# Weight splitting moved into the second phase, and scores on four row strips

### Which function is being tuned?

```python
x = x + tanh(g_xattn[0]) * xattn(layernorm(x), ctx)      # x, ctx: 16 x 256 x 256, f32
x = x + tanh(g_ffn[0]) * ffn(layernorm(x))

def xattn(query, ctx):                                   # 16 heads of 16
    q, k, v = query @ W_Q, ctx @ W_K, ctx @ W_V          # per head
    q, k = xpos(q), xpos(k, downscale=True)              # rotary, with scales
    sim = einsum('bhnd,bhsd->bhns', q, k) * decay_mask   # causal, gamma_h ** distance
    ret = einsum('bhns,bhsd->bhnd', sim, v)
    ret = (ret - mean(ret)) / sqrt(var(ret) + 1e-5)      # per head
    return ret * silu(query @ g_w.T + g_b) @ out_w.T + out_b

def ffn(x):                                              # D 256, F 512, 8 experts, top 2
    top2 of softmax(x @ Wg), normalised, as weights cw
    moe = sum_e cw_e * gelu(x @ Wu[e]) @ Wd[e]
    return gelu(x @ W1) @ W2 + moe
```

### What does the change do?

1. Of the 36 weight units only the first 11 (all of the shared expert and part of the routed ones) are still split in the first phase. The other 25 are loaded, copied by ScalarE and subtracted by VectorE in the second phase, one a step, beside the shared expert's tiles; the units are stored in another order (two up and two down for each expert). A unit's load is issued 12 steps and its split 6 steps ahead of the position in the pipeline; the first six loads are issued at the head of the phase, the seventh after the pad rows have been written. The output's first 12 tiles, stored in one go before, are now stored one a step. SyncE's loop is unrolled.
2. A score round writes four row strips to four PSUM banks (two strips of two banks before). Two of the four are halves of the banks that also take the transposes, so these wait for ScalarE's copy of the last scores.
3. The state product is issued one step later, at the head of the step, into the bank of the attention result; the product of state and queries is one full-height matmul for each half.
4. The zero-slotted keys have four slots in place of two, in the space of weight units that are not yet there.

```diff
-UP, DOWN = 0, 2 * (E + 1)
+UP, DOWN = 0, 2
+N1 = 11
+NW = NU - N1
...
-            KZ = s1("KZ", [P, 2, 2 * (D + 32)])
+            KZ = WFH[:, N1:N1 + 9, :].rearrange("p u n -> p (u n)").bitcast(F32).rearrange("p (a n) -> p a n", a=4)
...
-            bT = ps("bT", [P, 2 * KC, P], F32, c1)
+            bTQ = ps("bTQ", [P, 2, 2 * KC, P], F32, c1)
+            bT, bQT = bTQ[:, 0], bTQ[:, 1]
             bQK = ps("bQK", [P, 2 * D], F32, c1)
             bVG = ps("bVG", [P, 2 * D], F32, c1)
-            bQT = ps("bQT", [P, 2 * KC, P], F32, c1)
-            bS = [ps(f"bS{a}", [P, 4, P], F32, c1) for a in range(2)]
+            bSS = ps("bSS", [P, 2, 4, P], F32, c1)
+            bS = [bSS[:, a] for a in range(2)]
...
-            bSt = bQT[:, KC:2 * KC, :]
+            bSt = ret.rearrange("p (k n) -> p k n", k=KC)
+
+            bX = bTQ[:, :, :, :].rearrange("p b k n -> p (b k) n")[:, KC:3 * KC, :]
...
-                return KZ[:, t.slot(2), at:at + D]
+                return KZ[:, t.slot(4), at:at + D]
...
-            def pair(r, k):
-
-                return 4 * (k // 2) + 2 * r + k % 2
+            def strip_scores(r, j, a):
+
+                return bS[j][:, 2 * r + a, :] if j < 2 else bX[:, 2 * (j - 2) + a, :]
...
                 if s is None:
-                    return tile_of(LN1) + -after
+                    return None
                 s -= after
-                return Idx(s - FIRST) if 0 <= s - FIRST < NU else None
+                return Idx(s - FIRST) if 0 <= s - FIRST < N1 else None
...
                         pool.wait_ge(w_hi, u.at(1, 1))
+                        nc.gpsimd.tensor_tensor(WFL[:, bass.ds(u.at(1), 1), :].rearrange("p o n -> p (o n)"),
+                                                stage[:, u.slot(2), :],
+                                                WFH[:, bass.ds(u.at(1), 1), :].rearrange("p o n -> p (o n)"),
+                                                ALU.subtract).then_inc(w_lo, 1)
+
+                    t = tile_of(PROJ)
+                    if t is not None:
+                        pool.wait_ge(rots, t.at(1, 1))
+                        wait(pool, qt, t.at(1, -1))
                         c = tile_of(SCAT)
                         if c is not None:
                             pool.wait_ge(pos_done, c.at(1, 1))
                             pool.wait_ge(xn2_done, c.at(1, 1))
-                        nc.gpsimd.tensor_tensor(WFL[:, bass.ds(u.at(1), 1), :].rearrange("p o n -> p (o n)"),
-                                                stage[:, u.slot(2), :],
-                                                WFH[:, bass.ds(u.at(1), 1), :].rearrange("p o n -> p (o n)"),
-                                                ALU.subtract).then_inc(w_lo, 1)
-
-                    t = tile_of(PROJ)
-                    if t is not None:
-                        pool.wait_ge(rots, t.at(1, 1))
-                        wait(pool, qt, t.at(1, -1))
                         nc.gpsimd.tensor_tensor(QR[:, t.slot(2), :], QKC[:, 0:D], swp[:, 0:D], ALU.add)
                         wait(pool, kt, t.at(1, -1))
                         if t.c % 2 == 0:
-                            wait(pool, stated, t.per(2, 1))
+                            wait(pool, stated, t.per(2, 1, -1))
                         nc.gpsimd.tensor_tensor(keys(t), heads_of(QKC[:, D:2 * D]), heads_of(swp[:, D:2 * D]), ALU.add
                                                 ).then_inc(rotated, 1)
...
-                        if u is None:
+                        if tile_of(PROJ) is None:
...
-                        nc.scalar.activation(sim[:, 12:16, :], bS[1][:, :, :], ACT.Copy).then_inc(copied, 1)
+                        nc.scalar.activation(sim[:, 12:16, :], bX, ACT.Copy).then_inc(copied, 1)
...
-                    for a in range(2 - r):
-                        vec.tensor_tensor(sim[:, 8 * r + 4 * a:8 * r + 4 * a + 4, :], bS[a][:, :, :],
-                                          const("tri").unsqueeze(1).to_broadcast([P, 4, P]), ALU.mult
+                    tri = const("tri").unsqueeze(1)
+                    vec.tensor_tensor(sim[:, 8 * r:8 * r + 4, :].rearrange("p (b a) n -> p b a n", b=2),
+                                      bSS[:, :, 2 * r:2 * r + 2, :],
+                                      tri.unsqueeze(1).to_broadcast([P, 2, 2, P]), ALU.mult).then_inc(masked, 1)
+                    if r == 0:
+                        vec.tensor_tensor(sim[:, 4:8, :], bX, tri.to_broadcast([P, 4, P]), ALU.mult
                                           ).then_inc(masked, 1)
...
-                    if c is not None and c.c % 2 == 0:
-
-                        dve.wait_ge(stated, c.per(2, 1, 1))
-                        wait(dve, qs_done, c.per(2, 1))
+                    t = tile_of(PV)
+                    if t is not None and t.c % 2 == 0:
+
+                        dve.wait_ge(stated, t.per(2, 1, 1))
+                        wait(dve, qs_done, t.per(2, 1))
                         vec.tensor_tensor(S32[:, :, :].rearrange("p k n -> p (k n)"),
                                           bSt.rearrange("p k n -> p (k n)"), const("smask"), ALU.mult
                                           ).then_inc(sm_done, 1)
...
                     wait(pe, copied, t.at(1))
-                    for c in range(KC):
-                        for a, k_t in ((0, QT[:, KC + c, :]), (1, KO[:, c, :])):
-                            for j in range(2):
-                                q = slice(32 * (2 * r + j), 32 * (2 * r + j) + 32)
-                                z = mm(bS[j][:, 2 * c + a, :], k_t[q, :], QT[q, c, :], start=True, stop=True)
+                    for a, k_t in ((0, QT[:, KC + r, :]), (1, KO[:, r, :])):
+                        for j in range(4):
+                            q = slice(32 * j, 32 * j + 32)
+                            z = mm(strip_scores(r, j, a), k_t[q, :], QT[q, r, :], start=True, stop=True)
                     z.then_inc(scored, 1)
...
+                        wait(pe, copied, t.at(1, -2))
...
-                        if p.c % 2:
+                        if p.c % 2 == 0:
+
+                            pe.wait_ge(v_done, p.at(1, 1))
+                            for c in range(KC):
+                                for odd in range(2):
+                                    z = mm(bSt[:, c, :], zero_slotted(p, odd)[:, P * c:P * c + P],
+                                           V[:, p.slot(2), 4 * c:4 * c + 4, 0::3, :],
+                                           start=odd == 0, stop=odd == 1)
+                            z.then_inc(stated, 1)
+                        else:
                             pe.wait_ge(sm_done, p.per(2, 1, 1))
-                            for r in range(2):
-                                for c in range(KC):
-                                    z = mm(bRT[64 * c:64 * c + 64, r, :], S32[:, c, 64 * r:64 * r + 64], QT[:, c, :],
-                                           start=r == 0, stop=False)
+                            for c in range(KC):
+                                z = mm(bRT[:, c, :], S32[:, c, :], QT[:, c, :], start=c == 0, stop=False)
                             z.then_inc(qs_done, 1)
...
-                        wait(pe, sm_done, (w + 1).per(2, 1))
+                        wait(pe, copied, w.at(1))
...
                         pe.wait_ge(kt_out, w.at(1, 1))
-                        if w.c % 2 == 0:
-
-                            pe.wait_ge(v_done, w.at(1, 1))
-                            for c in range(KC):
-                                for odd in range(2):
-                                    z = mm(bSt[:, c, :], zero_slotted(w, odd)[:, P * c:P * c + P],
-                                           V[:, w.slot(2), 4 * c:4 * c + 4, 0::3, :],
-                                           start=odd == 0, stop=odd == 1)
-                            z.then_inc(stated, 1)
...
+                        if p.c % 2 == 0:
+                            pe.wait_ge(sm_done, p.per(2, 1, 1))
...
                                 for k in range(4):
-                                    g = pair(r, k)
+                                    g = 4 * r + k
                                     z = mm(bRT[32 * k:32 * k + 32, r, :],
                                            V[:, p.slot(2), g, 2 * a:2 * a + 2, :].rearrange("p a e -> p (a e)"),
-                                           sim[:, 8 * r + 4 * (k % 2) + 2 * (k // 2) + a, :],
+                                           sim[:, 8 * r + 2 * k + a, :],
                                            start=p.c % 2 == 0 and r == 0 and a == 0, stop=r == 1 and a == 1)
...
         with ExitStack() as c2:
             s2 = lambda name, shape, dt=F32: sb(name, shape, dt, c2)
...
             LOAD, XTR, UPS, HTR, DNS = 4, 2, 1, 0, -1
+            WLOAD, WPREP = 12, 6
             LOOPS = ((2, 10), (E0 + 5, E0 + 69))
-            STEPS = (-4, NP + 1)
-
-            def steps2(eng, step):
+            STEPS = (-6, NP + 1)
+
+            def steps2(eng, step, looped=True):
```

(75 more changed lines are left out.)

### What did one profiled run look like?

The page is one execution under the profiler, slowest core; times in us unless marked ns, Lnnn a source line. Parts: engine busy times, 40 slices in busy tenths (PEclk is TensorE's granted clock), DMA queues, the critical chain, the costliest instruction groups (busy, mean ns, idle before and its releaser), DMA issues. The chain is left out here.

```text
span 736.9 us, 22195 instructions
## 1 busy us (share of the span) xinstructions
PE 677.9 (92%) x7125; PEld 549.4 (75%) x7126; DVE 441.1 (60%) x1478; ACT 394.5 (54%) x917; POOL 457.1 (62%) x392
## 2 busy tenths in 40 slices
PE   2789999999999999999799499999999999999995
PEld 1667778788787778887588399877777777777774
DVE  5446788888888888888676244433433333333331
ACT  4444655565456545654554144466666666666663
POOL 3467789999999999999993000045445444444454
PEclk9899999999999999999999799999999999999998
DMA  6212122212221222221111461245555555555553
GB/s 246 58 58 60 42 61 88 75 56 86 86 65 64 86 86 61 67 66 59 44 39 39 164 195 52 81 82 85 86 74 83 81 78 85 80 78 85 80 73 42
DMA packets 46022, 58.47 MB, mean 79 GB/s; under 512 B 6130, under 2 KB 38514, under 8 KB 45428
## 3 DMA queue, kind: packets, MB, share of 16 engines
q1 hardware_dynamic: 31668, 39.12, 18.1%
q0 software_dynamic: 14304, 18.69, 16.2%
HBM read 34.91 MB, written 26.83 MB: 84 GB/s over the span
## 5 line engine op out<-in xcount | busy, mean ns | idle before, releaser
L1148 POOL DMA_INDIRECT out<-yb,xg x78 | 121.4, 1557 | 203.5 <-ACT yb L1198 199.7
L1382 PE MATMUL yD<-WFH,hs 128*128 (+1 forms) x784 | 144.4, 273 | 0.2 <-DVE hs L1266 0.2
L406 POOL TENSOR_TENSOR pout<-pin,pexp 128x2 f32<-128x2 f32 x78 | 124.1, 1603 | 20.8 <-DVE pin L724 20.2
L1266 DVE TENSOR_TENSOR hs<-hT,hs 128x512 f16<-128x512 f32 x78 | 53.9, 691 | 110.3 <-ACT hs L1180 110.3
L1382 PE MATMUL yD<-WFL,hs 128*128 (+1 forms) x392 | 106.8, 273 | 0.0
L1356 PE MATMUL uA<-WFH,xgs 128*128 x312 | 105.5, 379 | 0.5 <-issue 0.5
L1382 PEld LDWEIGHTS yD<-WFH,hs 128*128 128x128 f16 x784 | 76.7, 98 | 8.4 <-issue 0.5
L455 POOL DMA_INDIRECT rows_by_expert<-xn,posi x64 | 65.1, 1017 | 22.5 <-issue 15.0
L1169 ACT ACTIVATE g<-uA 128x512 f32<-128x512 f32 x78 | 46.6, 597 | 58.8 <-PE uA L1356 58.8
L523 ACT ACTIVATE rT<-bR 128x256 f32<-128x256 f32 x32 | 12.3, 383 | 122.0 <-PE bR L969 99.0
L643 DVE TENSOR_TENSOR sim<-bS,c 128x512 f32<-128x512 f32 x96 | 63.3, 687 | 23.7 <-PE bR L969 14.8
(11 more groups left out here) (179 smaller groups left out, 1735.0 us busy)
## 6 DMA issues: line engine op xcount, KB each, us to landing
xg<-rows_by_expert SPq DMA_DIRECT2D x78, 129.0 KB, 2.6
stage<-wf_in SPq DMA_DIRECT2D x36, 256.0 KB
X<-x_in SPq DMA_DIRECT2D x32, 128.0 KB, 2.9
ctxb<-ctx_in SPq DMA_DIRECT2D x32, 128.0 KB
out<-X SPq DMA_DIRECT2D x32, 128.0 KB, 1.8
rows_by_expert<-pad_in SPq DMA_DIRECT2D x16, 129.0 KB, 4.3
rows_by_expert<-pad_in SPq DMA_DIRECT2D x1, 1806.0 KB, 8.1
out<-yb,xg POOLq DMA_INDIRECT x78, 3.9
```

The lines of the kernel that those rows point to most:

```text
L406: nc.gpsimd.tensor_tensor(pout[:, m.slot(2), a:b], pin[:, m.slot(2), a:b], pexp[:, a:b], ALU.pow).then_inc(done, 1)
L1148: pool.indirect_dma_start(out_d[:, :], bass.IndirectOffsetOnAxis(ap=xg[:, j % RX, TK:TK + 1].bitcast(I32), axis=0), yb[:, j % RY, :], None ...
L1266: vec.tensor_tensor(flat(hs[:, p.slot(2), 1]), hidden(p, kind), flat(hs[:, p.slot(2), 0]), ALU.subtract).then_inc(h_lo, 1)
L1382: z = mm(yD[p.slot(2)][:, :], st, mo, start=k == 0 and q_ == 0, stop=k == FC - 1 and q_ == 2)
```

### How fast was the old version?

| | |
|---|---|
| measured time | 738.71 us |
| profiled execution: time, span | 738.9 us, 736.9 us |
| busy over the span: TensorE, GpSimd, VectorE, ScalarE | 677.9, 457.1, 441.1, 394.5 us |
| busy from 150 to 250 us: TensorE, GpSimd, VectorE, ScalarE | 96.78, 94.07, 87.42, 55.35 us |
| busy from 40 to 100 us: TensorE, GpSimd | 55.99, 42.28 us |
| busy from 440 to 470 us: TensorE, VectorE, ScalarE | 30.00, 13.62, 14.23 us |
| last work of the first phase, first of the second | 408.1 us, 413.9 us |
| granted TensorE clock, mean | 0.983 |

### Faster or slower?

Slower: a run takes 1.3% more time than it did.

The changed kernel takes 747.62 us (median of 4 runs, 745.94 to 748.75) against 738.62 us for the kernel before, timed with it: ratio 1.0131, 95% interval 1.0095 to 1.0168. It is slower by 9.0 us where 730 us was forecast. The profiled execution has a span of 747.0 us against 736.9.

What follows compares the result with a forecast made beforehand. The prediction took GpSimd to bound the first phase's steady part at 10.5 us a step, TensorE close behind. It summed 738.7 - 20 (first phase) + 11.5 (second-phase stall) to 730 us, range 720 to 743.

Steps and rivals of the forecast that it cites:

- The stall: Second phase: TensorE stands still about 10 us as ScalarE takes the late seventh load first, plus 1 to 2 us lower clock.
- the splitting itself fits under TensorE's time: Second phase: added work of 0.6 to 0.7 us a unit on ScalarE and VectorE fits under TensorE's 3 us a tile.
- Four score strips at the pace of two: First-phase score rounds: four strips at a time save up to 0.45 us a round; a little over even odds.
- strongest way to a slower end: Four strips no faster than two pairs: step 10.2 us, first phase gives back 8 us, pad stall costs 14: 745 us.
- I expect a step of 9.8 us: First phase, steady part: step falls from 10.5 to 9.8 us, 0.7 us times 25 steps, 18 us.
- 20 us for the first phase: First-phase gain: 18 us from 25 shorter steps and some 2 us more in the early steps, which TensorE bounds.

### Why was the prediction wrong?

**The main cause.** The changed kernel is 9.0 us slower since a queue order in the second phase stops TensorE, and the first phase, which should have paid for that, kept its step. The seventh weight load stands on SyncE's queue behind 17 pad writes and the wait for them. It lands at 431.3 us. ScalarE takes it in program order ahead of the hidden halves for which TensorE waits, and TensorE is idle for 12.16 us. Meanwhile a step of the first phase took 10.63 us, as before (10.59). With the pad rows written one DMA a step beside the shared expert, and nothing else of the changed kernel altered, the kernel took 734.02 us, 13.6 us less and under the 738.6 us of the kernel before.

**The stall, forecast at 11.5 us: right in kind, too small.** The second phase grew by 15.2 us (323.0 to 338.3). 12.16 us are the stall, 0.89 us come from a first, smaller wait ahead of it (1.19 us for 0.30), and 1.7 us the slower first tile behind it (24 matmuls in 2.74 us for 1.34, 12 in 1.61 for 1.31); some 0.5 us stay unassigned. The slower tile ran at a granted clock of 0.67 over 430 to 440 us, a mean of both levels (1.2 and 2.4 GHz); the 24 matmuls ran at the lower one, after TensorE had been busy for 1.14 of the 10 us to 430. The forecast had left out the first wait and taken some 10 us for the stall. It had the load land at 434 us in the kernel before's times, 20.1 us after the phase's first matmul; it landed 22.5 us after it. That the splitting itself fits under TensorE's time was nearly right: with the pads spread out the second phase was 325.1 us, 2.1 more than before.

**Four score strips at the pace of two: right, though given little over even odds.** Four strips take 0.22 to 0.23 us, the time of two before, and a round takes 0.73 us from its first matmul's start to its last one's end, where it took 1.16 us (253.73 to 254.89 in the kernel before). That is 0.43 us less, where the forecast said up to 0.45. TensorE's work in a step fell from 10.25 to 9.41 us. The Trainium skill, page "TensorE: Matmul & The Clock Gate", section "Measured speedup vs the span model", gives a speedup of 3.07x for four row tiles of 32 rows and 512 columns; the trace shows four as fast as two, twice the pace, for these 128-column f32 products, and no run here has one strip alone to compare. The forecast's strongest way to a slower end, 745 us by strips that are no faster, came near in time and was wrong in mechanism.

**The step that failed: "I expect a step of 9.8 us".** It was 10.63 us, where it had been 10.59. The forecast took a step to be as long as the fullest engine's work, and took work off two engines; it priced no wait that the change adds or uncovers. It gave 20 us for the first phase, and the profiled executions differ by 5.1 us there, 3.7 of them before the first tile's attention result (43.53 against 39.87 us). The kernel before was granted a clock of 0.66 from 30 to 40 us of its execution; every other kernel here was granted 1.00. Busy time by stretch of the kernel before, then of the changed one:

```profile
30.00:40.00 10.00, 7.92 (x56) 6.34 (x55) 4.69 (x11) 2.83 (x5) 3.75 (x4) 0.66 0.13 40
30.00:40.00 10.00, 7.70 (x119) 6.28 (x111) 5.49 (x13) 3.43 (x7) 5.13 (x7) 1.00 0.17 53
```

So most of the 3.7 us is likely the clock, and whether the change keeps it up or one execution was unlucky, the runs leave open. What came behind the first tile is some 1.5 us. Three parts:

- GpSimd was full, but its work was worth next to nothing. With the weight units moved alone, scores and state left as they were, the step was 10.48 us with TensorE 97.19 us busy in 100: TensorE stood 0.12 us behind GpSimd, and the kernel took 748.52 us with the second phase's stall in it.
- The shorter scores uncovered a wait for the gate. ScalarE writes the gate G only when VectorE has read its slot for y, in the same step. In the kernel before G ended 0.06 us ahead of the projections that overwrite its source (254.77 against 254.83 us); the score round that had covered it is now 0.43 us shorter, and TensorE waits 0.38 us. The kernel before, timelines of ScalarE and TensorE:

```profile
254.39 0.38 ACT L537 ACTIVATE G<-bVG 128x256 f32<-128x256 f32 x1 [0.52 <-DVE y L752]
254.50 0.39 PE L852 MATMUL bS<-QT,KO 32*128 32x128 f32 x4
254.83 0.39 PE L826 MATMUL bVG<-WAH,xcs 128*128 128x256 f16 x2
```

- The scores' third and fourth banks added a wait for a copy. They hold half the transposes too, so the next step's transposes wait until ScalarE has copied the last scores, which it does behind G and four more operations. The copy began at 261.17 us and ended at 261.78, and the transposes began at 261.93, 0.29 us late.

These two waits hold 0.58 of the 0.84 us a step by which TensorE's work had shrunk, and one hides the other. With the copy moved up alone the step was 10.33 us and the time 740.98; with four gate slots alone 10.52 us and 743.75, as TensorE then waited for the copy 10.1 us in 200 and not 4.7; with both 10.05 us and 732.22, which is 15.4 us less than the changed kernel with the stall still in place. Here is the ring (the chain of waits that leads from one step into the next) on ScalarE and VectorE, in the changed kernel's timelines:

```profile
259.60 0.38 ACT L542 ACTIVATE G<-bVG 128x256 f32<-128x256 f32 x1 [1.03 <-DVE y L761]
259.88 0.38 ACT L549 ACTIVATE sq<-bR 128x256 f32<-128x256 f32 x1
260.15 0.60 ACT L555 ACTIVATE xn<-X,nm,pout 128x256 f32 x1
260.64 0.38 ACT L565 ACTIVATE ys<-bY 128x256 f16<-128x256 f32 x1
260.90 0.39 ACT L568 ACTIVATE XT<-bY 128x256 f32 x1
261.17 0.61 ACT L575 ACTIVATE sim<-bTQ 128x512 f32<-128x512 f32 x1
```

```profile
259.14 0.42 DVE L761 TENSOR_TENSOR y<-bR,G 128x256 f32<-128x256 f32 x1 [0.31 <-PE bY L1007]
```

ScalarE is 45 of 100 us busy, yet from G's start at 259.60, right behind y, to the copy's end at 261.78 it works without a gap on the path that starts the next step. The Trainium skill, page "TensorEngine Tiling (Array Packing)", section "PSUM Bottleneck", warns that the copy out of PSUM, the memory that TensorE writes to, may become the limit once tiling has sped TensorE up. The trace agrees in part: a copy of 0.61 us delays TensorE, not by its length but by its place in the order, and beside the wait for the gate.

**The state product a step later comes with a third wait.** In every second step the product with V waits up to 0.7 us for VectorE's masked state, 6.3 us in 200 (7.0 with both edits), a wait that the kernel before does not show. The forecast said nothing of it. It was not undone by itself, so that the moved product causes it is argued and its price in time stays open.

The stall and the ring are each shown by runs of their own. The pads spread out and both ring edits in one kernel were not run.

### What carries over to other kernels?

Work moved to another phase brings its loads with it: follow them down the issuing queue to whatever they stand behind, and follow their consumer down its engine to what it holds up. When a step's fullest engine is relieved, look for the second (here 0.12 us behind) and then walk the ring of waits once with the new lengths, since an operation that ended just in time becomes a wait, and a bank given a second use brings another. One wait in a ring can hide another, so judge repairs together as well as apart.

### What did the runs show of the hardware?

VectorE's busy time fell from 87.42 to 80.13 us in 100, though its work was nearly the same. Small operations had stretched under GpSimd's additions and subtractions. Of the kernel before, lines view from 150 to 350 us, and then timelines of VectorE and of GpSimd:

```profile
L707 DVE TENSOR_SCALAR hot<-c,ix 128x8 f16<-128x8 f32 x19 | 11.5, 607 | 0.0
L693 DVE TENSOR_TENSOR xn<-m 128x1 f32<-128x1 f32 x19 | 8.6, 455 | 0.2
```

```profile
250.51 0.65 DVE L707 TENSOR_SCALAR hot<-c,ix 128x8 f16<-128x8 f32 x1
...
260.00 0.40 DVE L693 TENSOR_TENSOR xn<-m 128x1 f32<-128x1 f32 x1
```

```profile
250.41 0.72 POOL L446 TENSOR_TENSOR KZ<-QKC,swp 128x256 f32<-128x256 f32 x1
...
259.22 1.17 POOL L433 TENSOR_TENSOR WFL<-stage,WFH 128x512 f32 x1
```

The comparison of eight numbers ends at 251.16 us, 0.03 us behind GpSimd's addition (251.13), and the difference of two numbers at 260.40 us, 0.01 us behind GpSimd's subtraction (260.39). In the changed kernel, where they no longer fall beside these, the same two operations have a mean of 232 and 145 ns (607 and 455 before). The Trainium skill, page "SBUF — State Buffer", section "Who interferes with whom", says that a VectorE instruction with two SBUF inputs contends with a GpSimd instruction that reads SBUF, and one in a two-port mode with GpSimd altogether, and that the one issued first keeps the shared ports for its whole instruction. The trace agrees for the difference, which has two SBUF inputs; the comparison behaves alike, but the profile does not show in which mode it runs. With the weight units moved alone VectorE was busy 82.23 us in 100. So relieving GpSimd gave VectorE some 5 us in 100 as well, time that hardly counted here, as the step fell by 0.12 us only.

The queue also took time to issue alone: the 16 pad writes of 129 KB were issued over 12.62 us (413.67 to 426.29), most of them 0.71 us apart, and landed a median of 5.4 us after their issue. The seventh load, behind them and the wait for the last, was issued at 428.52 us.
